# RMS norms of a transformer kernel: the high part is rounded from PSUM, the low part is formed from PSUM, and the plain copy is made last

## The chip, the cores and the metric

The kernel runs on the 8 cores of one Trainium2 chip. No core talks to another: each computes 128 of the 1,024 rows of the output. The metric is the device time in microseconds of the slowest core.

## The reference

Four layers, each an attention followed by a feed-forward net, on x of 2 x 512 x 128. Layers 0, 1 and 3 are cross attentions and small nets; most of the time goes to the net of layer 2, itself a decoder of four blocks (called layers l = 0 to 3 below) with causal attention and eight experts:

```python
def _rms(x, w):
    return x * jax.lax.rsqrt(jnp.mean(x * x, axis=-1, keepdims=True) + EPS) * w
for l in range(L):
    res = x
    h = _rms(x, ln1_w[l])
    h = _attention(h, wq[l], wk[l], wv[l], wo[l], cos, sin, causal_bias)
    x = jnp.clip(res + h, -100.0, 100.0)
    res = x
    h = _rms(x, ln2_w[l])
    h = _moe(h, wr[l], wg[l], wu[l], wd[l])
    x = jnp.clip(res + h, -100.0, 100.0)
```

## The kernel before

Every core holds the 512 rows of its batch and computes all of them up to the last decoder layer, where only its own 128 rows go on (the "own" tile). Rows are treated in two halves of 256, so that one half's attention can run beside the other half's experts.

The four engines are programmed by hand with semaphores. What each one does, and in which order, comes from one list: `transformer_steps()` (L109) gives every step a due time in slots of 2.3 us, the list is sorted by it, and each engine walks through it and issues the steps that are its own, in that order and with the waits that each step states. A step that waits holds up everything behind it on its engine.

A norm is `normed(slot, l, w, h)` (L120): w = 0 ahead of the attention, w = 1 ahead of the experts, h the half (2 is the own tile). Its steps are: DVE squares and sums (`rms_square`, L2017), POOL takes the reciprocal root (L968), DVE scales the rows (`rms_scale`, L2033), PE turns them into the PSUM bank (`features`, L1250), ACT applies the weight `ln_w` and evicts to `xnT` (`tokens_out`, L1607) and rounds `xnT` to fp32r in `x_high` (L1610), and DVE forms `x_low` = `xnT` - `x_high` (`tokens_low`, L2094). The three readers differ:

- The projections of queries and keys (`project`, L1258, by `three_passes`, L1023 to L1027) and the experts' first products (`expert_up`, L1378) use `x_high` and `x_low`.
- The values' projection (L1266), the router (`route`, L1370, matmul at L1375) and, for the own tile alone, the experts (`own_experts`, L1412, L1433) use `xnT`.
- On PE the router stands ahead of the half's first `expert_up`.

`features` takes one of two spare PSUM banks in turn (`take_spare`, L1014): whoever is next but one in the list of spare users waits for the step that `READER` names as the bank's reader, which is `tokens` here.

There are 16 norms. In the order of their start they are called norm 1 to norm 16: 1 (l 0, w 0, half 0), 2 (0, 0, 1), 3 (0, 1, 0), 4 (1, 0, 0), 5 (0, 1, 1), 6 (1, 1, 0), 7 (1, 0, 1), 8 (2, 0, 0), 9 (1, 1, 1), 10 (2, 1, 0), 11 (2, 0, 1), 12 (3, 0, 0), 13 (2, 1, 1), 14 (3, 0, 1), 15 (3, 0, own), 16 (3, 1, own). All tiles are 256 columns wide, those of norms 15 and 16 128.

Of the kernel before, what the change touches and what calls it, by code (L numbers as in the profile page):

```python
# [7 lines left out]
F32 = mybir.dt.float32  # L8
# [4 lines left out]
ALU = mybir.AluOpType  # L13
ACT = mybir.ActivationFunctionType
# [65 lines left out]
def half_cols(h):  # L80
    return slice(half_tiles(h)[0] * P, (half_tiles(h)[-1] + 1) * P)
# [27 lines left out]
def transformer_steps():  # L109
# [7 lines left out]
    def at(slot, part, *key):  # L117
        steps.append((slot, part, key))

    def normed(slot, l, w, h):  # L120
        at(slot, "square", l, w, h)
        at(slot + 0, "rsqrt", l, w, h)
        at(slot + 0.49, "scale", l, w, h)
        at(slot + 0.81, "features", l, w, h)
        at(slot + 1.2, "tokens", l, w, h)
        at(slot + 1.79, "tokens_low", l, w, h)

    def project(slot, l, g, h, j):
        at(slot, "project", l, g, h, j)
# [271 lines left out]
for part, key in STEPS:  # L401
# [4 lines left out]
READER = {"ln_features": "x_low", "maxima": "maxima_out", "context_turn": "context_features", "stage_out": "add",  # L406
          "ternary_up": "relu", "query2": "query2_out", "values2": "values2_out", "input3": "input3_out",
          "turn3": "turn3_out", "keys_values4": "keys_values4_out", "query4": "query4_low", "mean": "mean_scale",
          "features": "tokens", "project": "rotate", "wo": "add_attn", "route": "top",
          "context_scores": "context_probs", "spread": "place", "keys2": "keys2_out", "values_of2": "values_of2_out",  # L410
          "turn2": "turn2_out", "gate3": "silu3", "up3": "hidden3", "weights3": "weights3_out"}
IN_WIDE = ("context_scores", "spread", "keys2", "values_of2", "turn2", "gate3", "up3", "weights3")
# [14 lines left out]
def number(part, *key):  # L427
    return NUMBER[part, key]
# [6 lines left out]
def spare_bank(part, *key):  # L435
    return (4, 7)[TURN[part, key] % 2]
# [35 lines left out]
def transformer_program(nc, a, out):  # L472
    with ExitStack() as ctx:
# [8 lines left out]
        bank = [psum[:, i, :] for i in range(8)]  # L482
# [6 lines left out]
        xnT = sb("xnT", [P, (NT + 1) * P])  # L489
        x_high, x_low = (sb(f"x_{part}", [P, (NT + 1) * P], F32R) for part in ("high", "low"))  # L490
# [18 lines left out]
        ln_w = sb("ln_w", [P, 2, L])  # L509
# [19 lines left out]
        top = sb("top", [P, NT, NE])  # L529
# [135 lines left out]
        with ExitStack() as parts:  # L665
# [42 lines left out]
        projected, rotated, rope_done, high_ready, low_ready, v_ready = (  # L708
            sem(n) for n in ("projected", "rotated", "rope_done", "high_ready", "low_ready", "values_ready"))
# [16 lines left out]
        read_signal = {"x_low": early_low, "maxima_out": maxima_out, "context_features": ctx_oT_ready, "add": x_updated,  # L726
                       "relu": relu_done, "query2_out": q2_out, "values2_out": v2_out, "input3_out": xqT_ready,
                       "turn3_out": hqT_ready, "keys_values4_out": prepared_out, "query4_low": q4_low, "mean_scale": weights_dve,
                       "tokens": rms_xT, "rotate": rotated, "values_out": v_ready, "add_attn": attn_added, "top": lg_read,
                       "context_probs": ctx_exp, "place": placed, "keys2_out": prepared_out, "values_of2_out": prepared_out,  # L730
                       "turn2_out": t2_out, "silu3": silu3_done, "hidden3": hid_done, "weights3_out": wT_ready}

# [273 lines left out]
        def _(pe):  # L1006
# [251 lines left out]
            def project(l, g, h, j):  # L1258

                tiles = half_tiles(h)  # L1260
                to = take_spare("project", (l, g, h, j), HD * TPH if j == VALUES else len(tiles) * P)
                pe.wait_ge(xl_ready, number("tokens_low", l, 0, h))
                pe.wait_ge(awl_ready, number("aw_low", l, g))
                if j == VALUES:
                    for i, t in enumerate(tiles):
                        mm = pe.matmul(to[:, i * HD:(i + 1) * HD], xnT[:, tok(t)], aw[:, g, AW_V:AW_V + HD],  # L1266
                                       start=True, stop=True)
                else:
                    o = AW_K if j == KEYS else (j - 1) * P
                    mm = three_passes(to, (aw_high[:, g, o:o + P], aw_low[:, g, o:o + P]), half_cols(h))  # L1270
                mm.then_inc(projected, 1)
# [97 lines left out]

            def route(l, h):  # L1370
                to = take_spare("route", (l, h), len(half_tiles(h)) * NE)
                pe.wait_ge(rms_xT, number("tokens", l, 1, h))
                pe.wait_ge(ld_3, 80)
                for i, t in enumerate(half_tiles(h)):
                    mm = pe.matmul(to[:, i * NE:(i + 1) * NE], xnT[:, tok(t)], router[:, l, :], start=True, stop=True)  # L1375
                mm.then_inc(lg_full, 1)
# [162 lines left out]
        def _(act):  # L1539
# [62 lines left out]
            def tokens_out(l, w, h):  # L1602

                cols = half_cols(h)
                act.wait_ge(rms_tp, number("features", l, w, h))
                act.wait_ge(ld_3, 80)
                nc.scalar.activation(xnT[:, cols], bank[spare_bank("features", l, w, h)][:, 0:cols.stop - cols.start], ACT.Copy,  # L1607
                                     scale=ln_w[:, w, l:l + 1]).then_inc(rms_xT, 1)
                act.wait_ge(rms_xT, number("tokens", l, w, h))
                nc.scalar.copy(x_high[:, cols], xnT[:, cols]).then_inc(xh_ready, 1)  # L1610

            def attn_weights_high(l, g):
                act.wait_ge(ld_aw[g], 16 * (l + 1))
# [70 lines left out]
            for part, key in STEPS:  # L1684
# [55 lines left out]
                                         bias=l2bqk[:, 0:1]).then_inc(q4_high, 1)  # L1740
                elif part == "tokens":
                    tokens_out(*key)
                elif part == "aw_high":
                    attn_weights_high(*key)
                elif part == "w_high":
# [37 lines left out]
        def _(dve):  # L1783
# [307 lines left out]
            def tokens_low(l, w, h):  # L2091
                cols = half_cols(h)
                dve.wait_ge(xh_ready, number("tokens", l, w, h))
                nc.vector.tensor_tensor(x_low[:, cols], xnT[:, cols], x_high[:, cols].bitcast(F32),  # L2094
                                        ALU.subtract).then_inc(xl_ready, 1)

            def attn_weights_low(l, g):
                dve.wait_ge(awh_ready, number("aw_high", l, g))
# [380 lines left out]
```

## Time and profile before

| | us |
|---|---|
| time before, median of 3 runs (lowest, highest) | 867.24 (865.91, 868.92) |
| span of the profiled execution, slowest core (core 1); it has no other time on record | 862.6 |
| spans of the eight cores | 841.6 to 862.6 |
| PE busy | 704.7 |
| DVE busy | 533.8 |
| ACT busy | 350.3 |
| POOL busy | 282.3 |

The span runs from the first to the last instruction of the slowest core; it is 4.6 us under the median of the timed runs. A timeline row gives the start in us from the span's start, the duration in us, the engine (PE for matmuls, PEld for the weight loads that go before them), the line of the kernel, the operation, what it writes and reads, and in brackets how long the engine had been idle and who ended that.

### The profile page before, as it was taken

The numbers are of one execution on the slowest core, as the hardware profiler recorded it, in microseconds if no ns is written. First come the engines' busy times: TensorE is split into PE (matmuls) and PEld (weight loads), VectorE is DVE, ScalarE is ACT, GpSimd is POOL, SyncE is SP. The second block draws the span as 40 slices with busy tenths as digits, with TensorE's granted clock in tenths as the row PEclk, the third lists the DMA queues.
The fourth block names the chain that finished last, engine by engine and source line by source line (L and its number), as shares of the span: only waits on it lengthen the run. The fifth ranks groups of instructions, "written<-read, shape, count | busy, mean of one in ns | idle before, by whom it ended". The sixth has DMA issues, their size and how long they took to land.

```text
span 862.6 us, 13798 instructions; the slowest of 8 cores (841.6 to 862.6 us)
## 1 busy us (share of the span) xinstructions
PE 704.7 (82%) x4753; PEld 612.6 (71%) x4753; DVE 533.8 (62%) x1443; ACT 350.3 (41%) x759; POOL 282.3 (33%) x394
## 2 busy tenths in 40 slices
PE   0977488247869788999999899999989998699758
PEld 0766375226758777788899787898987887568747
DVE  2444854874586585876639867763888644663452
ACT  2123245022344444655335555643546532253221
POOL 6035541221355033736301455451035420341000
PEclk9998688657687897899899898999999999779869
DMA  7200000002041000000013000000400003600004
GB/s 204 77 2 1 0 1 1 0 1 80 1 132 40 2 12 12 18 5 2 25 43 105 22 12 12 1 26 1 147 13 22 11 2 97 221 1 1 2 1 150
DMA packets 13421, 32.44 MB, mean 38 GB/s; under 512 B 2932, under 2 KB 6158, under 8 KB 13224
## 3 DMA queue, kind: packets, MB, share of 16 engines
q1 hardware_dynamic: 13352, 31.54, 12.0%
q8 instruction: 40, 0.66, 0.3%
q14 instruction: 29, 0.24, 0.1%
HBM read 31.47 MB, written 0.07 MB: 37 GB/s over the span
## 4 chain that ended last, share of the span: by engine, by line
PE 57%; DVE 21%; issue 10%; POOL 7%; ACT 4%; DMA 1%; POOLq 0%; DVEq 0%; ACTq 0%
PE psum L1349 10%; PE psum L1296 4%; PE psum L1025 4%; PE psum L1407 3%; PE psum L1320 3%; PE psum L1027 3%; PE psum L1026 3%; PE psum L1327 3%; PE psum L1367 3%; DVE negmax L2149 2%; DVE q_parts L2137 2%; PE psum L1357 2%; POOL rot_cos L976 2%; PE psum L1433 1%; POOL rot_sin L975 1%
## 5 line engine op out<-in xcount | busy, mean ns | idle before, releaser
L1349 PEld LDWEIGHTS psum<-v_ones,probs_block 128*128 128x128 f32 x1088 | 153.7, 206 | 11.4 <-issue 0.5
L1349 PE MATMUL psum<-v_ones,probs_block 128*128 128x65 f32 x1088 | 146.8, 282 | 0.0
L1662 ACT ACTIVATE probs_block<-psum 128x512 f32<-128x512 f32 x136 | 81.1, 598 | 105.1 <-PE psum L1327 104.3
L2149 DVE TENSOR_REDUCE negmax<-psum 128x2 f32<-128x1024 f32 (+3 forms) x104 | 88.2, 850 | 45.2 <-PE psum L1301 30.8
L988 POOL TENSOR_TENSOR q_shift<-ident,negmax 64x256 fp32r<-64x256 f32 x104 | 67.0, 645 | 133.7 <-issue 77.1
L975 POOL TENSOR_TENSOR rot_sin<-rot_sin,rope 128x256 f32<-128x256 f32 x80 | 61.6, 771 | 95.4 <-DVE rot_sin L2122 93.9
L1296 PE MATMUL psum<-k_high,q_parts 128*128 128x512 f32 (+3 forms) x208 | 76.3, 428 | 10.3 <-DVE negmax L2149 5.8
L1327 PE MATMUL psum<-q_shift,k_low 128*128 128x512 f32 x136 | 71.4, 525 | 6.1 <-POOL q_shift L988 6.1
L1320 PE MATMUL psum<-q_parts,k_high 128*128 128x512 f32 x136 | 69.2, 509 | 0.0
L976 POOL TENSOR_TENSOR rot_cos<-rot_cos,rot_sin 128x256 f32<-128x256 f32 (+1 forms) x88 | 64.5, 733 | 6.9
L2137 DVE TENSOR_TENSOR q_parts<-rot_cos,q_parts 64x256 fp32r<-64x256 f32 (+1 forms) x112 | 59.3, 530 | 9.8 <-ACT q_parts L1654 7.5
L1025 PE MATMUL psum<-x_high,w_high 128*128 128x256 f32 x192 | 58.6, 305 | 0.3 <-issue 0.3
L968 POOL TENSOR_TENSOR rstd<-var_eps,half_power 128x2 f32<-128x2 f32 (+1 forms) x16 | 11.4, 712 | 140.6 <-DVE var_eps L2027 140.6
L1653 ACT CAST q_shift<-rot_cos 64x256 fp32r<-64x256 f32 (+1 forms) x112 | 43.6, 389 | 33.0 <-POOL rot_cos L976 31.8
L1407 PE MATMUL psum<-stream,hmo 128*128 128x128 f32 x384 | 51.6, 277 | 4.1 <-DVE hmo L2185 4.1
L1026 PE MATMUL psum<-x_high,w_low 128*128 128x256 f32 x192 | 55.0, 286 | 0.0
L1027 PE MATMUL psum<-x_low,w_high 128*128 128x256 f32 x192 | 54.8, 285 | 0.0
L1296 PEld LDWEIGHTS psum<-k_high,q_parts 128*128 128x128 f32 x208 | 44.8, 217 | 13.7 <-issue 9.3
L2121 DVE TENSOR_TENSOR rot_cos<-psum,rope 128x256 f32<-128x256 f32 x80 | 33.6, 420 | 33.6 <-PE psum L1027 32.8
L2185 DVE TENSOR_TENSOR hmo<-psum,sil 128x512 f32<-128x512 f32 x48 | 33.1, 689 | 28.1 <-ACT sil L1764 27.8
L1407 PEld LDWEIGHTS psum<-stream,hmo 128*128 128x128 f32 x384 | 46.8, 191 | 5.0 <-DVE hmo L2185 4.9
L1764 ACT ACTIVATE sil<-psum 128x512 f32<-128x512 f32 x48 | 28.7, 598 | 51.8 <-PE psum L1027 51.6
(356 smaller groups left out, 1664.1 us busy)
## 6 DMA issues: line engine op xcount, KB each, us to landing
stream<-in_expert_w SPq DMA_DIRECT2D x32, 384.0 KB, 3.3
stream<-in_expert_w SPq DMA_DIRECT2D x8, 768.0 KB, 6.5
aw<-in_attn_w SPq DMA_DIRECT2D x16, 224.0 KB, 2.6
wo_sb<-in_wo SPq DMA_DIRECT2D x4, 512.0 KB, 3.6
rope<-in_rope SPq DMA_DIRECT2D x1, 1024.0 KB, 6.4
nv_space<-in_nvw SPq DMA_DIRECT2D x1, 768.0 KB, 10.1
work<-in_l1wq SPq DMA_DIRECT2D x1, 512.0 KB
work<-in_l1wk SPq DMA_DIRECT2D x1, 512.0 KB
```

What stands on the lines that cost most here:

```text
L976: pool.tensor_tensor(to_c, to_c, to_s, ALU.add).then_inc(rope_done, 1)
L1025: pe.matmul(to, w[0], x_high[:, cols], start=True, stop=False)
L1026: pe.matmul(to, w[1], x_high[:, cols], start=False, stop=False)
L1027: return pe.matmul(to, w[0], x_low[:, cols], start=False, stop=True)
L1296: pe.matmul(to, q_parts[:, g, 2 * pair + e, query_cols_in_half(l, qt)], k_high[:, g, 0:n], start=e == 0 or not pair_in_bank(i), stop=False)
L1320: pe.matmul(to, k_high[:, g, tok(kb)], q, start=True, stop=False)
L1327: pe.matmul(to, k_low[:, g, tok(kb)], q_shift[:, g, :, query_cols_in_half(l, qt)], start=False, stop=True).then_inc(block_full, 1)
L1349: mm = pe.matmul(bank[5 + i % 2][:, h * VC:(h + 1) * VC], probs_block[:, b % PBUFS, tok(h)], v_ones[:, g, kb, :], start=first and h == 0, ...
L1407: mm = pe.matmul(bank[output_bank(l, h, e, n)][:, tok(t)], hmo[:, n % 2, c * HS + t * P:c * HS + (t + 1) * P], stream[:, e, 2 * FF2 + c * ...
L1662: nc.scalar.activation(probs_block[:, b % PBUFS, :], bank[2 + b % SBUFS], ACT.Exp).then_inc(block_exp, 1)
L2137: ins = nc.vector.tensor_tensor(head[other], rotary(rot_c, slot, l, h, j)[mine], head[mine].bitcast(F32), ALU.subtract)
L2149: nc.vector.tensor_reduce(negmax[:, i % 3, 2 * pair:2 * pair + 2], scores, AX.X, ALU.max, negate=True).then_inc(max_done, 1)
```

## The change

The step that ACT does first (`tokens`) now writes `x_high` straight from PSUM, weight applied and rounded. DVE's `tokens_low` computes PSUM x `ln_w` - `x_high` in one `scalar_tensor_tensor`. A new ACT step, `tokens_copy`, evicts the plain `xnT` from PSUM, after it has waited for `tokens_low`. The values' projection and the router wait for `tokens_copy`, and it is the step that frees the spare bank. The due time of `tokens_low` moves from 1.79 to 1.3 slots behind the norm's start, and `tokens_copy` is due at 1.36.

```diff
         at(slot + 1.2, "tokens", l, w, h)
-        at(slot + 1.79, "tokens_low", l, w, h)
+        at(slot + 1.3, "tokens_low", l, w, h)
+        at(slot + 1.36, "tokens_copy", l, w, h)
...
-          "features": "tokens", "project": "rotate", "wo": "add_attn", "route": "top",
+          "features": "tokens_copy", "project": "rotate", "wo": "add_attn", "route": "top",
...
                 pe.wait_ge(xl_ready, number("tokens_low", l, 0, h))
                 pe.wait_ge(awl_ready, number("aw_low", l, g))
                 if j == VALUES:
+                    pe.wait_ge(rms_xT, number("tokens_copy", l, 0, h))
...
                 to = take_spare("route", (l, h), len(half_tiles(h)) * NE)
-                pe.wait_ge(rms_xT, number("tokens", l, 1, h))
+                pe.wait_ge(rms_xT, number("tokens_copy", l, 1, h))
...
                 act.wait_ge(rms_tp, number("features", l, w, h))
                 act.wait_ge(ld_3, 80)
+                turned = bank[spare_bank("features", l, w, h)][:, 0:cols.stop - cols.start]
+                nc.scalar.activation(x_high[:, cols], turned, ACT.Copy, scale=ln_w[:, w, l:l + 1]).then_inc(xh_ready, 1)
+
+            def tokens_copy(l, w, h):
+
+                cols = half_cols(h)
+                act.wait_ge(xl_ready, number("tokens_low", l, w, h))
                 nc.scalar.activation(xnT[:, cols], bank[spare_bank("features", l, w, h)][:, 0:cols.stop - cols.start], ACT.Copy,
                                      scale=ln_w[:, w, l:l + 1]).then_inc(rms_xT, 1)
-                act.wait_ge(rms_xT, number("tokens", l, w, h))
-                nc.scalar.copy(x_high[:, cols], xnT[:, cols]).then_inc(xh_ready, 1)
...
                 dve.wait_ge(xh_ready, number("tokens", l, w, h))
-                nc.vector.tensor_tensor(x_low[:, cols], xnT[:, cols], x_high[:, cols].bitcast(F32),
-                                        ALU.subtract).then_inc(xl_ready, 1)
+                turned = bank[spare_bank("features", l, w, h)][:, 0:cols.stop - cols.start]
+                nc.vector.scalar_tensor_tensor(x_low[:, cols], turned, ln_w[:, w, l:l + 1], x_high[:, cols].bitcast(F32),
+                                               ALU.mult, ALU.subtract).then_inc(xl_ready, 1)
```

The order of PE, POOL and SP is the same instruction for instruction. ACT's and DVE's orders move around the norms; three places follow.

ACT at norm 6 (norm 10 is alike), before; `sil` is an expert's activation, `w_high` the rounded weights of an expert:

```order
279 L1764 ACTIVATE sil<-psum 128x512 x4
280 L1607 ACTIVATE xnT<-psum,ln_w 128x256
281 L1610 CAST x_high<-xnT 128x256
282 L1626 CAST w_high<-stream 128x512
283 L1764 ACTIVATE sil<-psum 128x512
```

and after:

```order
279 L1773 ACTIVATE sil<-psum 128x512 x4
280 L1610 ACTIVATE x_high<-psum,ln_w 128x256
281 L1633 CAST w_high<-stream 128x512
282 L1616 ACTIVATE xnT<-psum,ln_w 128x256
283 L1773 ACTIVATE sil<-psum 128x512
```

The eviction of `xnT` has moved from two places ahead of a `w_high` to just behind it, and both stand ahead of the next `sil`.

DVE at norm 4, before; the four `q_parts` are low parts of rotated queries, for which `rows` on PE waits, and `negmax` are row maxima:

```order
398 L2033 TENSOR_SCALAR xn<-y,rstd 128x128 x2
399 L2149 TENSOR_REDUCE negmax<-psum 128x2
400 L2137 TENSOR_TENSOR q_parts<-rot_cos,q_parts 64x256 x4
401 L2094 TENSOR_TENSOR x_low<-xnT,x_high 128x256
402 L2149 TENSOR_REDUCE negmax<-psum 128x2 x2
```

and after:

```order
398 L2042 TENSOR_SCALAR xn<-y,rstd 128x128 x2
399 L2159 TENSOR_REDUCE negmax<-psum 128x2
400 L2147 TENSOR_TENSOR q_parts<-rot_cos,q_parts 64x256 x2
401 L2104 SCALAR_TENSOR_TENSOR x_low<-psum,ln_w,x_high 128x256
402 L2147 TENSOR_TENSOR q_parts<-rot_cos,q_parts 64x256 x2
403 L2159 TENSOR_REDUCE negmax<-psum 128x2 x2
```

`x_low` now stands ahead of the last two `q_parts`.

DVE at norms 14 and 15, before; `y<-y,own_is` picks the own tile, and the squares and `var_eps` behind it begin norm 15:

```order
933 L2060 TENSOR_SCALAR y<-y,own_is 128x128
934 L2062 SCALAR_TENSOR_TENSOR y<-y,own_is 128x128 x3
935 L2023 SCALAR_TENSOR_TENSOR xn,sq_sum<-y 128x128
936 L2027 TENSOR_SCALAR var_eps<-sq_sum 128x1
937 L2094 TENSOR_TENSOR x_low<-xnT,x_high 128x256
```

and after:

```order
934 L2069 TENSOR_SCALAR y<-y,own_is 128x128
935 L2071 SCALAR_TENSOR_TENSOR y<-y,own_is 128x128 x3
936 L2104 SCALAR_TENSOR_TENSOR x_low<-psum,ln_w,x_high 128x256
937 L2032 SCALAR_TENSOR_TENSOR xn,sq_sum<-y 128x128
938 L2036 TENSOR_SCALAR var_eps<-sq_sum 128x1
```

Norm 14's `x_low` has gone ahead of norm 15's squares.

## Rows read from the trace of the kernel before

**Rows 1.** The page: engines' busy time, the clock by slice, the last chain

```profile
PE 704.7 (82%) x4753; PEld 612.6 (71%) x4753; DVE 533.8 (62%) x1443; ACT 350.3 (41%) x759; POOL 282.3 (33%) x394
...
PEclk9998688657687897899899898999999999779869
...
PE 57%; DVE 21%; issue 10%; POOL 7%; ACT 4%; DMA 1%; POOLq 0%; DVEq 0%; ACTq 0%
```

**Rows 2.** PE's waits in all: us in total, times, longest

```profile
PE psum L1025 <- DVE x_low L2094: 1.6, 1, 1.6
```

**Rows 3.** Groups by form: count, then us busy and mean ns

```profile
L2194 DVE SCALAR_TENSOR_TENSOR y<-psum,comb,y 128x128 f32<-128x128 f32 x96 | 28.9, 342 | 0.9 <-PE psum L1407 0.7
...
L1607 ACT ACTIVATE xnT<-psum,ln_w 128x256 f32<-128x256 f32 x14 | 6.6, 474 | 21.4 <-PE psum L1255 21.1
...
L1610 ACT CAST x_high<-xnT 128x256 fp32r<-128x256 f32 x14 | 5.7, 405 | 0.4
```

**Rows 4.** The makers of x_low, line by line: ns min/median/max

```profile
L2094 DVE TENSOR_TENSOR x_low<-xnT,x_high x16: 293/425/771, 224.7 to 806.3; 128x256 fp32r<-128x256 f32 x14, 128x128 fp32r<-128x128 f32 x2
L1809 DVE TENSOR_TENSOR x_low<-psum,x_high x8: 410/424/425, 20.3 to 210.4; 128x256 fp32r<-128x256 f32 x8
...
L2295 DVE SCALAR_TENSOR_TENSOR x_low<-psum,l2bqk,x_high x2: 478/478/478, 182.8 to 213.6; 128x256 fp32r<-128x256 f32 x2
```

**Rows 5.** Timeline at norm 3

```profile
293.10 0.47 ACT L1607 ACTIVATE xnT<-psum,ln_w 128x256 f32<-128x256 f32 x1 [5.62 <-PE psum L1255]
...
293.64 0.93 PEld L1375 LDWEIGHTS psum<-router,xnT 128*128 128x128 f32 x4 [0.98 <-issue]
...
294.04 0.42 DVE L2094 TENSOR_TENSOR x_low<-xnT,x_high 128x256 fp32r<-128x256 f32 x1 [0.59 <-ACT x_high L1610]
294.54 0.29 PEld L1025 LDWEIGHTS psum<-x_high,w_high 128*128 128x128 f32 x1
```

**Rows 6.** Timeline at norm 5

```profile
422.92 0.47 ACT L1607 ACTIVATE xnT<-psum,ln_w 128x256 f32<-128x256 f32 x1 [0.76 <-PE psum L1255]
...
423.46 0.52 PEld L1375 LDWEIGHTS psum<-router,xnT 128*128 128x128 f32 x4 [0.40 <-issue]
```

**Rows 7.** Timeline at norm 13

```profile
717.19 0.52 PEld L1375 LDWEIGHTS psum<-router,xnT 128*128 128x128 f32 x4 [0.82 <-issue]
...
718.09 0.28 PEld L1025 LDWEIGHTS psum<-x_high,w_high 128*128 128x128 f32 x1 [0.37 <-issue]
```

**Rows 8.** Timeline at norm 16

```profile
805.58 0.37 ACT L1607 ACTIVATE xnT<-psum,ln_w 128x128 f32<-128x128 f32 x1 [6.16 <-PE psum L1255]
...
806.01 0.30 PEld L1375 LDWEIGHTS psum<-router,xnT 128*128 128x128 f32 x2 [0.67 <-issue]
```

**Rows 9.** Timeline at norm 6 and 6 us behind it

```profile
451.84 0.61 ACT L1626 CAST w_high<-stream 128x512 fp32r<-128x512 f32 x1
...
452.08 0.53 PEld L1375 LDWEIGHTS psum<-router,xnT 128*128 128x128 f32 x4
...
452.39 0.60 ACT L1764 ACTIVATE sil<-psum 128x512 f32<-128x512 f32 x1
...
458.57 0.97 PEld L1407 LDWEIGHTS psum<-stream,hmo 128*128 128x128 f32 x8 [1.41 <-DVE hmo L2185]
```

**Rows 10.** Timeline at norm 4

```profile
330.10 0.47 ACT L1607 ACTIVATE xnT<-psum,ln_w 128x256 f32<-128x256 f32 x1
330.10 0.85 DVE L2137 TENSOR_TENSOR q_parts<-rot_cos,q_parts 64x256 fp32r<-64x256 f32 x2 [0.57 <-ACT q_parts L1654]
...
331.01 0.19 PEld L1296 LDWEIGHTS psum<-k_high,q_parts 128*128 128x128 f32 x1 [1.95 <-DVE q_parts L2137]
```

**Rows 11.** Timeline at norm 12

```profile
654.36 0.73 DVE L2094 TENSOR_TENSOR x_low<-xnT,x_high 128x256 fp32r<-128x256 f32 x1
...
654.50 0.19 PEld L1025 LDWEIGHTS psum<-x_high,aw_high 128*128 128x128 f32 x1
```

**Rows 12.** Timeline at norm 15

```profile
746.38 0.77 DVE L2094 TENSOR_TENSOR x_low<-xnT,x_high 128x128 fp32r<-128x128 f32 x1 [0.18 <-ACT x_high L1610]
```

More of the change, by code:

```diff
@@ L728, in transformer_program @@
                        "turn3_out": hqT_ready, "keys_values4_out": prepared_out, "query4_low": q4_low, "mean_scale": weights_dve,
-                       "tokens": rms_xT, "rotate": rotated, "values_out": v_ready, "add_attn": attn_added, "top": lg_read,
+                       "tokens_copy": rms_xT, "rotate": rotated, "values_out": v_ready, "add_attn": attn_added, "top": lg_read,
                        "context_probs": ctx_exp, "place": placed, "keys2_out": prepared_out, "values_of2_out": prepared_out,
@@ L1742, in _ @@
                     tokens_out(*key)
+                elif part == "tokens_copy":
+                    tokens_copy(*key)
                 elif part == "aw_high":
```

## The prediction

> **What bounds the kernel.** I read the page first. PE is busy for 82% of the span and makes up 57% of the chain that ended last, DVE 21%; ACT makes up 4% [rows 1]. So a step of ACT counts for nothing by its length, only where PE waits for it or for DVE behind it. Next the list of PE's waits: for `x_low`, which this change brings forward, PE waited once, for 1.6 us [rows 2]. Then the timelines around all 16 norms. What the reader is to see there is who follows the eviction on PE. At norms 3, 5 and 13 the router's weight load starts 0.07 us after `xnT` is written, so the eviction of `xnT`, not `x_low`, is what PE stands on [rows 5 to 7]; at norm 16 it starts 0.06 us after it [rows 8]; norm 9 looks like norm 5.
>
> **What a norm costs now and then.** Let T be the start of the first ACT step. Before: `xnT` is written at T+0.47 [rows 3], `x_high` at T+0.91 (0.03 hand-over, 0.41), and `x_low` ends at T+1.36, from 294.04 + 0.42 - 293.10 [rows 5]. After: `x_high` takes the form of the old `xnT` step, PSUM source with a scale, 0.47. The new `x_low` has no row of its own; the nearest is the `scalar_tensor_tensor` that makes an `x_low` from PSUM in the attention of stage 4, 0.478 against 0.425 for the old form [rows 4]; bounds are 0.42 and 0.77, the ends of the old form. With 0.04 of hand-over `x_low` ends at T+0.99, 0.37 earlier. `xnT` follows at T+0.99+0.04+0.47 = T+1.50, **1.03 later**. The change trades 0.37 where nearly nobody waits for 1.03 where PE waits.
>
> The rows bear on one more thing: the old `x_low`, with both inputs in SBUF, takes up to 0.771, those with one input in PSUM never over 0.425 and 0.478 [rows 4]. The Trainium skill's page SBUF — State Buffer, section Who interferes with whom, says that a VectorE instruction with two SBUF inputs contends with a GpSimd one that reads SBUF, and one with a single SBUF input does not. The trace agrees in those rows; it is the reason to expect no long `x_low` any more. Against the change stands VectorE: DVE Perf Modes, section on the TRN2 errata: a PSUM source has a fixed cost of 120 cycles against 58 of an SBUF source, so by an estimate from the page 0.065 us more per `x_low`, some 0.5 us more over the eight norms below. The trace disagrees with it: 0.424 from PSUM, 0.425 from SBUF, so the sum leaves that out.
>
> **Part by part.**
> - *Routers at norms 3, 5, 9*: PE's router load starts 1.03 later each, and everything behind it on PE is queued: `expert_up` at norm 3, a block of scores at 5 and 9. At norm 3 `x_low` is no help, since `up` starts where the router's loads end at 293.64 + 0.93 [rows 5]. 3 x 1.03 = +3.1. Bounds: 0 if a later wait swallows them, 1.3 each if the new `x_low` took 0.77.
> - *Norm 13*: the same 1.03, but the four loads take 0.52 there, and by 718.09 single loads are at 0.28, the slow clock [rows 7]. Moved to 718.22 they take 0.93 as in norm 3 [rows 5], so `up` starts at 719.15 for 718.09: +1.06. Were they still fast it would be 0.65.
> - *Norm 16*: tiles of 128. `x_high` 0.37, `x_low` 0.34 (the 128-column form from PSUM [rows 3]), `xnT` 0.37, two hand-overs of 0.04: T+1.16 for T+0.37, +0.79 [rows 8]. The own experts read `xnT` itself, so neither half is wanted here. Nothing hides it.
> - *Norms 6 and 10*: `w_high` comes between [rows 9], so `xnT` ends at T+0.48+0.03+0.61+0.03+0.48 = 452.64 and the router's load moves from 452.08 to 452.71, +0.63. But PE later waits 1.41 for `hmo` [rows 9], which hangs on ACT's queue (`sil`, `w_high`, two table loads). The `sil` moves from 452.39 to 452.67. PE's 0.63 vanishes in the 1.41 and ACT's +0.28 takes its place: 2 x 0.28 = +0.56.
> - *Norm 4*: `x_low` now stands ahead of two `q_parts` for which PE waits 1.95. It needs `x_high`, done at 330.57, ends at 331.09, and the two (0.85) end at 331.96 for 330.95: +1.02 [rows 10]. This `x_low` belongs to the next layer, and nobody needs it soon. Bounds: 0.5, if the two end in less, and 1.3.
> - *Norm 12*: the bank. The second projection behind `features` takes the same bank, and it is now freed by the copy. `x_low` cannot start before 654.36 (DVE is busy), ends at 654.84, the copy at 655.35; PE loads at 655.42 for 654.50: +0.92 [rows 11]. At norm 8 that projection comes well behind the copy: 0.
> - *Norms 14 and 15*: norm 14's `x_low` goes ahead of norm 15's squares, which puts norm 15 off by its 0.48 and a hand-over, less what PE had to spare: +0.49. Then norm 15's `x_low` starts 0.32 sooner behind T: no cast (0.405 for 256 columns [rows 3]; the eviction shrinks by 0.10 for 128 columns [rows 3, 8], so I take 0.30 by the same step) and a hand-over less. It takes 0.34 for 0.77 [rows 12], -0.43: together -0.26. If it still collides with POOL, +0.2. Here sits the one wait of [rows 2].
> - *Norms 1, 2, 7, 8, 11*: PE is busy with other work when the new times fall due. Norm 2's `x_low` goes ahead of one row maximum, up to 0.2; taken as 0. The values' projections wait for a copy that is long done.
> - POOL, SP and the DMAs are not moved. The number of instructions stays.
>
> Sum: 3.09 + 1.06 + 0.79 + 0.56 + 1.02 + 0.92 - 0.26 = **+7.2 us** on a span of 862.6. The median of the timed runs is 867.24, 4.6 over that span; I add the sum to it: **874.4 us**. A measurement of this kernel can tell about 0.3%, 2.6 us, from no change: 864.6 to 869.8.
>
> **Rivals.**
> 1. *Later waits swallow part.* Norm 6 shows how: a chain that does not pass through the delayed instruction ends last a few us on. For: DVE is 21% of the chain. Against: elsewhere the rows and maxima behind the delay start from PE. If the delays inside running attention (5, 9, 12) go and those at an idle PE stay (3, 4, 13, 16), and 6 and 10 with them: 7.2 - 2.06 - 0.92 = +4.2, 871.5; if 4, 6 and 10 go too, +2.6, 869.8.
> 2. *Faster: the early halves pay.* If the router and the bank had slack for the copy, each norm would give back 0.37, 16 x 0.37 = 5.9, and 0.4 at norm 15: 861. It decides at whether PE has 1.03 of other work ahead of the router. For it: norms 6, 7, 10, 11, where it has. Against: the 0.07 of [rows 5 to 7].
> 3. *The clock.* The granted clock falls to 6 or 8 tenths in many slices [rows 1], and four router loads take 0.93 at one level and 0.52 at the other [rows 5, 6]. A PE that idles 1 us longer may be granted less behind it. A slice of 21.6 us one tenth lower costs 2.2 us of PE time, times PE's 57% of the chain 1.2; three such slices: 7.2 + 3.7 = +10.9, 878.1.
> 4. *It does not do what it says*: the copy would not come last, or the waits would be met anyway. The printed order shows the copy behind `x_high` at all 16 norms, and its wait names DVE's step; only chance is left, and it would be 867.
>
> **Chances.** The sum as it stands 0.57; swallowed in part 0.20, of which 0.09 within 0.3%; the clock 0.15; faster 0.07; nothing 0.01. That makes slower 0.83, within 0.3% 0.10, faster 0.07. The range leaves out the faster case, half of what lies within 0.3% and the far end of the clock: 869.5 to 879.5.
>
> **What would show it.** In the changed profile: an `x_high` step from PSUM at 0.47, the `x_low` step near 0.48 and none near 0.77; the router's load at norms 3, 5, 9, 13 starting 1.5 to 1.6 behind T (1.2 at norm 16); at norm 4 PE's wait for `q_parts` near 3.0 in place of 1.95; at norm 12 a new wait of PE for an ACT step; at norms 6 and 10 the wait for `hmo` shortened from 1.41 to about 1.0. I am wrong if those waits stand there and the span is not some 7 us longer (rival 1), or if the mean clock of the core has fallen by over 0.005 (rival 3).

## The result and the profile after

The changed kernel takes 884.49 us (median; 884.11 us the fastest), the kernel before, measured beside it, 868.08 us: ratio **1.0203**, 95% interval 1.0123 to 1.0282. A median here is over all executions of a kernel, while ratios and intervals leave out the slow ones, in which the cores of a die run at a lower clock (one of the four took 921.19 us). The forecast was 874.4 us with a range of 869.5 to 879.5. The direction was right and the size was not: +16.4 us in place of +7.2.

The page of the changed kernel, its slowest core (core 0, span 883.0 us). The rows answer to [rows 1]:

```profile
PE 724.5 (82%) x4753; PEld 631.8 (72%) x4753; DVE 534.2 (61%) x1443; ACT 351.6 (40%) x759; POOL 283.1 (32%) x394
...
PEclk9988788657878897799799798978999988577768
...
PE 60%; DVE 20%; issue 9%; POOL 6%; ACT 4%; POOLq 0%; DVEq 0%; ACTq 0%
```

PE executes the same 4753 matmuls in 724.5 us for 704.7 (core 1 before): 20 us more for the same work. DVE, ACT and POOL each stay within 1.5 us. An engine whose work has not changed and that is busy longer runs slower, and PE's chain share goes from 57% to 60%. The cores' mean clock says so too, here those of core 1, which was the slowest before:

```profile
core 1: 862.6 us, clock 0.873
```

```profile
core 1: 880.0 us, clock 0.841
```

The first is the kernel before, the second the changed one. Over the eight cores the clock lay between 0.873 and 0.897 and now lies between 0.841 and 0.876.

**The steps by themselves came as forecast.** The groups of the changed kernel by form, then the line of `x_low` with min/median/max, against [rows 3, 4]:

```profile
L2104 DVE SCALAR_TENSOR_TENSOR x_low<-psum,ln_w,x_high 128x256 fp32r<-128x256 f32 x14 | 6.8, 482 | 6.8 <-ACT x_high L1610 6.7
L1616 ACT ACTIVATE xnT<-psum,ln_w 128x256 f32<-128x256 f32 x14 | 6.6, 475 | 7.7 <-DVE x_low L2104 7.6
L1610 ACT ACTIVATE x_high<-psum,ln_w 128x256 fp32r<-128x256 f32 x14 | 6.6, 474 | 21.9 <-PE psum L1256 21.7
```

```profile
L2104 DVE SCALAR_TENSOR_TENSOR x_low<-psum,ln_w,x_high x16: 351/484/485, 221.2 to 818.6; 128x256 fp32r<-128x256 f32 x14, 128x128 fp32r<-128x128 f32 x2
```

`x_high` takes 0.474, `x_low` 0.482 with 0.485 as its longest, where the old one reached 0.771. Norms 3, 9, 13 and 16 on core 1, each with the ACT step that starts the norm and the router's load, against [rows 5, 7, 8]:

```profile
290.24 0.47 ACT L1610 ACTIVATE x_high<-psum,ln_w 128x256 fp32r<-128x256 f32 x1 [5.36 <-PE psum L1256]
...
291.81 0.93 PEld L1377 LDWEIGHTS psum<-router,xnT 128*128 128x128 f32 x4 [1.85 <-issue]
...
583.69 0.47 ACT L1610 ACTIVATE x_high<-psum,ln_w 128x256 fp32r<-128x256 f32 x1 [0.75 <-PE psum L1256]
...
585.26 0.93 PEld L1377 LDWEIGHTS psum<-router,xnT 128*128 128x128 f32 x4 [1.42 <-issue]
...
722.55 0.47 ACT L1610 ACTIVATE x_high<-psum,ln_w 128x256 fp32r<-128x256 f32 x1 [5.63 <-PE psum L1256]
...
724.12 0.93 PEld L1377 LDWEIGHTS psum<-router,xnT 128*128 128x128 f32 x4 [2.01 <-issue]
...
818.20 0.37 ACT L1610 ACTIVATE x_high<-psum,ln_w 128x128 fp32r<-128x128 f32 x1 [6.64 <-PE psum L1256]
...
819.42 0.50 PEld L1377 LDWEIGHTS psum<-router,xnT 128*128 128x128 f32 x2 [1.56 <-issue]
```

Three times the load starts 1.57 us behind T, and 1.22 at norm 16: the forecast's 1.5 to 1.6 and 1.2. The number to stop at is another: the four loads of norm 9 take 0.93 here. What they took before is in the timeline of the kernel before, core 1, two rows of norm 9:

```profile
583.70 0.47 ACT L1607 ACTIVATE xnT<-psum,ln_w 128x256 f32<-128x256 f32 x1 [0.76 <-PE psum L1255]
...
584.24 0.52 PEld L1375 LDWEIGHTS psum<-router,xnT 128*128 128x128 f32 x4 [0.39 <-issue]
```

**Where the time went.** On core 1 both kernels start norm 9 at 583.25 us, so what follows can be laid side by side. The stretch from norm 9 to norm 10 in windows, first the kernel before, then the changed one (columns: window, its length, busy us and instructions of PE, PEld, DVE, ACT, POOL, then PEclk, DMA share, GB/s):

```profile
583.25:585.00 1.75, 1.47 (x11) 1.23 (x11) 1.19 (x4) 0.88 (x2) 0.46 (x1) 0.97 0.00 0
585.00:588.40 3.40, 3.40 (x16) 3.10 (x15) 1.26 (x12) 0.74 (x2) 0.00 (x0) 0.51 0.00 0
588.40:592.00 3.60, 3.60 (x27) 3.11 (x26) 2.89 (x11) 1.52 (x4) 1.24 (x2) 1.00 0.00 0
...
583.25:608.51 25.26, 24.52 (x187) 22.91 (x188) 11.69 (x46) 8.90 (x17) 2.38 (x4) 0.93 0.09 25
```

```profile
583.25:586.00 2.75, 1.43 (x10) 1.33 (x10) 1.22 (x3) 0.95 (x2) 0.46 (x1) 0.83 0.00 0
586.00:590.00 4.00, 4.00 (x18) 3.51 (x17) 1.28 (x11) 0.74 (x2) 0.00 (x0) 0.50 0.00 0
590.00:594.00 4.00, 4.00 (x16) 3.41 (x16) 2.55 (x9) 0.93 (x3) 1.23 (x2) 0.50 0.00 0
594.00:598.00 4.00, 4.00 (x17) 3.41 (x17) 0.61 (x2) 1.22 (x3) 0.00 (x0) 0.50 0.00 0
598.00:602.00 4.00, 3.54 (x30) 3.31 (x29) 1.22 (x4) 1.09 (x3) 0.00 (x0) 0.91 0.00 0
...
583.25:613.90 30.65, 28.88 (x187) 26.86 (x188) 11.75 (x46) 8.98 (x17) 2.38 (x4) 0.78 0.09 22
```

The same 187 matmuls, 25.26 us before and 30.65 after: +5.39 where the sum had +1.03. PE was at 1.2 GHz (0.50) for some 3.4 us before, and for at least 12 us after. It was fully busy in the windows at 0.50: PE waits for nobody there, the work runs at half speed. All of core 1 as a table; the starts are those of the `features` matmuls in each timeline, the clock that of the windows between them:

| stretch, core 1 | before us (clock) | after us (clock) | longer by | the sum had |
|---|---|---|---|---|
| norm 3 to 4 | 34.85 (0.92) | 37.01 (0.91) | 2.16 | 1.03 |
| norm 4 to 5 | 95.22 (0.89) | 95.03 (0.89) | -0.19 | 1.02 |
| norm 5 to 6 | 28.13 (0.82) | 29.15 (0.82) | 1.02 | 1.03 |
| norm 6 to 9 | 132.65 | 132.27 | -0.38 | 0.28 |
| norm 9 to 10 | 25.26 (0.93) | 30.65 (0.78) | 5.39 | 1.03 |
| norm 10 to 13 | 107.69 | 107.95 | 0.26 | 1.20 |
| norm 13 to 14 | 26.03 (0.93) | 28.88 (0.76) | 2.85 | 1.06 |
| norm 14 to 16 | 63.01 (0.79) | 66.99 (0.69) | 3.98 | -0.26 |
| norm 16 to the end | 57.36 (0.84) | 62.28 (0.71) | 4.92 | 0.79 |

They add up to +20.0; core 1 reached norm 3 2.6 us earlier than before, so its span is +17.4. Where the clock of a stretch is the same (norm 5 to 6), the sum is met to a hundredth. Where it falls (9, 13, and everything behind 14), the stretch grows by 2.9 to 5.4 us for terms of -0.26 to 1.06. Norm 3 to 4 grew by twice its term at nearly the same clock on this core, on the mean of the eight by 1.1 us.

One profiled execution of one core can mislead, so here is the same for all eight cores, mean us of a stretch:

| kernel | 3 to 4 | 4 to 5 | 5 to 6 | 9 to 10 | 13 to 14 | 16 to next stage | mean span |
|---|---|---|---|---|---|---|---|
| before | 35.6 | 90.1 | 25.3 | 24.2 | 26.4 | 17.8 | 850.5 |
| after | 36.7 | 94.8 | 29.2 | 30.1 | 27.8 | 19.4 | 872.8 |
| `wait_only` | 36.9 | 93.3 | 29.9 | 29.9 | 28.0 | 19.1 | 872.9 |
| `copy_first` | 35.6 | 90.4 | 25.9 | 24.4 | 27.1 | 18.0 | 855.4 |
| `fill` | 36.0 | 95.1 | 24.7 | 24.8 | 28.0 | 18.9 | 864.1 |
| `before_fill` | 36.6 | 92.4 | 24.5 | 24.5 | 26.5 | 18.7 | 855.7 |
| `w1_only` | 37.1 | 91.2 | 28.5 | 29.9 | 27.3 | 19.0 | 864.7 |
| `w0_only` | 35.4 | 95.8 | 25.5 | 24.4 | 27.7 | 17.9 | 862.2 |
| `router_late` | 36.8 | 95.3 | 23.9 | 23.9 | 28.7 | 19.7 | 864.2 |
| `fill_more` | 35.4 | 96.4 | 24.6 | 24.6 | 26.0 | 19.0 | 861.4 |
| `warm` | 34.8 | 94.3 | 23.8 | 23.8 | 26.2 | 17.9 | 854.6 |
| `norm9_only` | 35.7 | 91.4 | 25.0 | 29.1 | 27.3 | 18.0 | 862.9 |
| `w0_late` | 36.9 | 90.9 | 28.9 | 29.0 | 28.6 | 19.3 | 866.6 |

The last column is not to be compared down the rows: each row is one execution, they come from different chips, and the profiled one of the kernel before, at 850.5, was a quick one (the 15 on the chip of `copy_first` that its ratio uses have mean spans of 853.9 to 859.0). The two stretches in running attention, 5 to 6 and 9 to 10, carry the most, 9.8 us together; 4 to 5, with 4.7, is taken up at the end. From norm 9 to 10 the eight cores need 23.6 to 25.3 us before and 29.2 to 30.7 after. The shorter value is a core that keeps its clock, from the kernel before, core 3:

```profile
568.40:592.00 23.60, 22.85 (x187) 21.45 (x188) 11.64 (x46) 8.91 (x17) 2.37 (x4) 1.00 0.10 32
```

### The profile page after: what moved, and what is told of

Read it like the earlier page. It is cut to its first block, busy times and chain, and to the rows that moved or that the text cites. A ratio compares the mean times of both kernels' runs of the same rounds, so it can differ in the third digit from the quotient of the medians.

```text
span 883.0 us, 13831 instructions; the slowest of 8 cores (863.9 to 883.0 us)
## 1 busy us (share of the span) xinstructions
PE 724.5 (82%) x4753; PEld 631.8 (72%) x4753; DVE 534.2 (61%) x1443; ACT 351.6 (40%) x759; POOL 283.1 (32%) x394
## 4 chain that ended last, share of the span: by engine, by line
PE 60%; DVE 20%; issue 9%; POOL 6%; ACT 4%; POOLq 0%; DVEq 0%; ACTq 0%
PE psum L1351 11%; PE psum L1298 4%; PE psum L1026 4%; PE psum L1322 4%; PE psum L1409 3%; PE psum L1329 3%; PE psum L1027 3%; PE psum L1028 3%; PE psum L1369 3%; PE psum L1435 3%; DVE negmax L2159 2%; DVE q_parts L2147 2%; PE psum L1359 2%; PE psum L1423 1%; PE psum L1103 1%
## 5 line engine op out<-in xcount | busy, mean ns | idle before, releaser
L1351 PEld LDWEIGHTS psum<-v_ones,probs_block 128*128 128x128 f32 x1088 | 160.3, 214 | 12.2 <-issue 0.4
L1351 PE MATMUL psum<-v_ones,probs_block 128*128 128x65 f32 x1088 | 152.4, 289 | 0.0
L2159 DVE TENSOR_REDUCE negmax<-psum 128x2 f32<-128x1024 f32 (+3 forms) x104 | 88.2, 850 | 49.0 <-PE psum L1303 30.1
L976 POOL TENSOR_TENSOR rot_sin<-rot_sin,rope 128x256 f32<-128x256 f32 x80 | 61.4, 768 | 94.5 <-DVE rot_sin L2132 92.9
L1329 PE MATMUL psum<-q_shift,k_low 128*128 128x512 f32 x136 | 74.2, 546 | 6.1 <-POOL q_shift L989 6.1
L1322 PE MATMUL psum<-q_parts,k_high 128*128 128x512 f32 x136 | 72.3, 531 | 0.0
L1660 ACT CAST q_shift<-rot_cos 64x256 fp32r<-64x256 f32 (+1 forms) x112 | 43.6, 389 | 31.8 <-POOL rot_cos L977 30.8
L1773 ACT ACTIVATE sil<-psum 128x512 f32<-128x512 f32 x48 | 28.7, 598 | 50.7 <-PE psum L1028 50.5
```

What stands on the lines that cost most here:

```text
L1322: pe.matmul(to, k_high[:, g, tok(kb)], q, start=True, stop=False)
L1329: pe.matmul(to, k_low[:, g, tok(kb)], q_shift[:, g, :, query_cols_in_half(l, qt)], start=False, stop=True).then_inc(block_full, 1)
L1351: mm = pe.matmul(bank[5 + i % 2][:, h * VC:(h + 1) * VC], probs_block[:, b % PBUFS, tok(h)], v_ones[:, g, kb, :], start=first and h == 0, ...
L2159: nc.vector.tensor_reduce(negmax[:, i % 3, 2 * pair:2 * pair + 2], scores, AX.X, ALU.max, negate=True).then_inc(max_done, 1)
```

## The experiments

Two theories stood after the result. A: PE idles about 1 us longer ahead of the router, and it is this wait, with the clock that the wait brings down, that costs. B: it is the new steps, their PSUM sources, or the bank that is held longer. The runs went to three chips, with medians of the kernel before of 868.07 us (`copy_first`, `wait_only`, `fill`, `w0_late`), 870.67 (`norm9_only`, `w0_only`, `router_late`, `warm`) and 861.6 (`w1_only`, `before_fill`, `fill_more`); a ratio is always to the kernel before on the same chip.

### copy_first

The new steps, but the copy comes first again and the router waits for it alone; `x_low` frees the bank:

```diff
...
-                act.wait_ge(rms_xT, number("tokens", l, w, h))
-                nc.scalar.copy(x_high[:, cols], xnT[:, cols]).then_inc(xh_ready, 1)
+                turned = bank[spare_bank("features", l, w, h)][:, 0:cols.stop - cols.start]
+                nc.scalar.activation(x_high[:, cols], turned, ACT.Copy, scale=ln_w[:, w, l:l + 1]).then_inc(xh_ready, 1)
...
-                nc.vector.tensor_tensor(x_low[:, cols], xnT[:, cols], x_high[:, cols].bitcast(F32),
-                                        ALU.subtract).then_inc(xl_ready, 1)
+                nc.vector.scalar_tensor_tensor(x_low[:, cols], turned, ln_w[:, w, l:l + 1], x_high[:, cols].bitcast(F32),
+                                               ALU.mult, ALU.subtract).then_inc(xl_ready, 1)
```

> The changed kernel with the plain copy first again: ACT evicts xnT from PSUM, then rounds x_high from PSUM, DVE forms x_low from PSUM; due times as before. Theory A (the late copy costs the time, directly and through the clock): ratio to before 0.995 to 1.005, stretch from norm 9 to norm 10 on core 1 near 25.3 us, not 30.6. Theory B (reading PSUM three times is what costs): ratio stays over 1.01.

Measured: 863.94 us, 0.9987 (0.9959 to 1.0015). The steps and their sources cost nothing that this can tell, and the bank is held until `x_low` has ended here too; only the order is left. B falls.

### wait_only

The kernel before with one line more: the router also waits for `x_low`, as if the copy came behind it.

```diff
                 pe.wait_ge(rms_xT, number("tokens", l, 1, h))
+                pe.wait_ge(xl_ready, number("tokens_low", l, 1, h))
```

> The kernel before, with one wait more: the router also waits for x_low, so it starts some 0.9 us later at norms 3, 5, 9, 13, 16. Theory A: most of the loss comes back with no other part of the change, ratio 1.010 to 1.020, stretch from norm 9 to norm 10 near 30 us with a clock near 0.8. Theory B, or losses mainly from norms 4, 12, 14 and 15: ratio 1.002 to 1.006.

Measured: 883.7 us, 1.021 (1.0127 to 1.0292), at the upper edge of what was expected. The whole loss, with every step of the old kernel. Norm 9 to 10 of core 1:

```profile
578.70:607.90 29.20, 27.36 (x187) 25.64 (x188) 11.80 (x46) 8.91 (x17) 2.42 (x4) 0.82 0.09 26
```

One of its eight cores kept its clock all the same, core 5:

```profile
572.27:596.94 24.67, 22.87 (x188) 21.46 (x188) 11.79 (x46) 8.91 (x17) 2.39 (x4) 1.00 0.10 30
```

That is 1.0 us over the 23.6 of an undisturbed core, the lateness and nothing else. Five profiles have a late router at norm 9 and no filling (after, `wait_only`, `w1_only`, `norm9_only`, `w0_late`): of their 40 readings from norm 9 to 10, four are such ones (24.6 to 24.8) and 36 lie at 27.6 to 31.7. So the late router makes the low clock very likely here, and not certain.

### fill

The changed kernel, and six 128x128 matmuls of no use ahead of the wait of each half's router, so that PE works while it would wait (their results go to columns of the bank that nobody reads):

```diff
+                if h != OWN_HALF:
+                    spare = bank[spare_bank("route", l, h)]
+                    for _ in range(6):
+                        pe.matmul(spare[:, 256:384], ident[:, :], ident[:, :], start=True, stop=True)
                 pe.wait_ge(rms_xT, number("tokens_copy", l, 1, h))
```

> The changed kernel, with six 128x128 matmuls of the unit matrix on PE ahead of the router's wait at the six half norms (w = 1), into unused columns. PE is busy while it waits, the waits themselves stay. Theory A with the clock as the greater part: ratio 1.005 to 1.012, stretch from norm 9 to 10 near 26.5 us at a clock over 0.9. If the clock has nothing to do with the idle time: ratio as the changed kernel, 1.02.

Measured: 870.3 us, 1.0044 (1.0012 to 1.0076). That is a little under the expected 1.005. More work on the engine that bounds the kernel takes some 14 of the 17.6 us away (1.0203 less 1.0044, of 868). That holds for the slowest core; the mean span of the eight cores, over the executions that the ratios use, shows less of a gain: 863.9 us in `fill` for 856.1 in the kernel before, a ratio of 1.009, where `wait_only` has 1.019. Core 1 from norm 9 to 10:

```profile
577.90:602.80 24.90, 24.44 (x200) 23.09 (x200) 11.93 (x46) 8.98 (x17) 2.39 (x4) 0.99 0.11 31
```

Thirteen matmul records more, and 5.75 us less than the 30.65 of the changed kernel.

### before_fill

Does filling help in any case? The same six in the kernel before.

```diff
+                if h != OWN_HALF:
+                    spare = bank[spare_bank("route", l, h)]
+                    for _ in range(6):
+                        pe.matmul(spare[:, 256:384], ident[:, :], ident[:, :], start=True, stop=True)
                 pe.wait_ge(rms_xT, number("tokens", l, 1, h))
```

> The kernel before with six 128x128 matmuls ahead of each half's wait of the router, as in fill. They end about 1.0 us behind the point at which the router starts in the kernel before, so the router is as late as in the changed kernel, and PE does not idle. Theory A: the lateness alone costs little, 1.000 to 1.008, near fill's 1.004. Rival B: the lateness itself is what costs: 1.015 to 1.021. Rival C: filling lifts the clock in any case, also where nothing was lost: under 0.997.

Measured: 866.34 us, 1.0042 (1.0018 to 1.0065). Norm 9 on core 1, PE's loads, and its stretch to norm 10:

```profile
576.27 0.20 PEld L1255 LDWEIGHTS psum<-ident,xn 128*128 128x128 f32 x2 [0.92 <-issue]
...
576.81 1.43 PEld L1375 LDWEIGHTS psum<-ident 128*128 128x128 f32 x12
578.15 0.53 PEld L1379 LDWEIGHTS psum<-router,xnT 128*128 128x128 f32 x4
```

```profile
576.30:600.80 24.50, 24.05 (x200) 22.75 (x201) 11.80 (x46) 8.91 (x17) 2.39 (x4) 1.00 0.11 29
```

The router loads 1.88 us behind the transposes' load, for 1.02 before and 2.04 in the changed kernel: nearly as late as there. PE has not idled, the clock is 1.00, and the stretch is 24.5 on all eight cores (24.4 to 24.5): 0.9 more than the undisturbed 23.6. This is what lateness costs by itself, and the term 1.03 of the forecast was sound. Over the six halves the ratio gives 3.6 us (1.6 to 5.6). Rival C wanted a ratio under 0.997: the filling does bring the three cores at 28.1 between norms 5 and 6 down to 24.5, but the lateness outweighs that, so C falls as well.

### router_late

The changed kernel, with the router of norms 5 and 9 one slot later in the order, behind a block of scores and what hangs on it:

```diff
+        if h == 1 and l < 2:
+            slot += 1.0
         at(slot, "route", l, h)
```

> The changed kernel with the router of norms 5 and 9 one slot later, so PE does a block of scores, its values and two rows of scores ahead of it and no longer waits for the copy. Theory A: the stretch from norm 9 to norm 10 near 24 to 25.5 us, ratio 1.008 to 1.014. If the stretch stays at 30 us, it is not the router's wait that costs it.

Measured: 870.5 us, 1.002 (0.9997 to 1.0043), better than was expected. Core 1:

```profile
581.80:605.50 23.70, 22.69 (x187) 21.42 (x188) 11.17 (x46) 8.77 (x17) 2.41 (x4) 1.00 0.10 27
```

The copy still comes last; PE simply has other work ahead of the router. Two norms of sixteen bring back about 1.8% of 2.0% (on the mean span of the cores the ratio is 1.005). The two norms weigh more than core 1's profile alone would say, since norm 5 had lost its clock there already before (28.13 us); on five of the other cores it had not (23.6 us).

### norm9_only, w0_only, w1_only

The new form at some norms, the old one at the rest, by a test in the four functions that the change touches:

```diff
+def new_form(l, w, h):
+    return (l, w, h) == (1, 1, 1)
```

For `w0_only` the test is `w == 0`, for `w1_only` `w == 1`.

> The kernel before with the changed form at norm 9 alone. Theory A (one late router at this place holds the clock low): the stretch from norm 9 to norm 10 takes 29 to 31 us on most cores in place of 23.6 to 25.3, and the ratio is 1.004 to 1.008, several times the 1.03 us of the wait. Theory D (the clock of that stretch falls because of what the earlier norms did): the stretch stays at 24 to 26 us, ratio 1.000 to 1.002.

Measured: 875.79 us, 1.0071 (1.0019 to 1.0122). One norm costs 6.2 us, a third of the loss. Six of the eight cores need 29 us or more from norm 9 to 10, the other two 24.8 and 27.6. Core 1:

```profile
582.80:612.40 29.60, 27.80 (x188) 26.04 (x189) 11.97 (x46) 8.98 (x17) 2.41 (x4) 0.81 0.08 23
```

> The changed form at the norms ahead of the attention (w = 0), the old one at w = 1: no late router. By my sum this holds norms 4, 12, 14 and 15: +1.0, +0.9 and -0.3, so +1.7 us, ratio 1.000 to 1.004. If the difference of w0_late to the change is real, norm 4 or 14 drives the clock as well, and the ratio is 1.004 to 1.008.

Measured: 873.62 us, 1.0016 (0.9978 to 1.0054).

> The changed kernel with the new order at the norms with w=1 alone (2, 3, 5, 6, 9, 10, 13 and the own half of layer 3, norm 16), the old one at w=0. The router waits only for w=1. Theory A (an idle PE ahead of the router, and the clock that is granted behind it): all of the loss is here, 880 to 886, 1.015 to 1.021, with the stretch from norm 9 to norm 10 above 28 us on the cores where it is 25 before. Rival (the two kinds of norm share the loss): at or under 1.010.

Measured: 875.95 us, 1.017 (1.0124 to 1.0216), norm 9 to 10 at 29.1 to 30.8 us on all cores. (Norm 2 has w=0 and is not among them; seven norms are.) The two shares, 1.7% and 0.2%, make 1.9% of the 2.0%: the loss is at the norms with a router. The bank at norm 12 and `x_low` at norm 4, 1.94 us of the forecast, stand among the other nine, whose whole is 1.4 us and not to be told from nothing (-1.9 to 4.7).

### w0_late

The changed kernel with the old due times at the norms with w=0:

```diff
-        at(slot + 1.3, "tokens_low", l, w, h)
-        at(slot + 1.36, "tokens_copy", l, w, h)
+        at(slot + (1.3 if w else 1.79), "tokens_low", l, w, h)
+        at(slot + (1.36 if w else 1.85), "tokens_copy", l, w, h)
```

> The changed kernel with the due times of before (1.79, the copy at 1.85) for the norms ahead of the attention: DVE's order at norms 4 and 14 is as before, the w = 1 norms are as in the change. If the reordering costs its 1.0 at norm 4 and 0.5 at norm 15: 1 to 2 us less than the changed kernel, ratio 1.017 to 1.020. If the early x_low at norm 4 drives the clock too: ratio under 1.015.

Measured: 879.69 us, 1.0159 (1.009 to 1.0229). Against 1.0203 (1.0123 to 1.0282) the intervals overlap, so the run does not settle what the due times are worth. It does show that most of the loss is there without them.

### fill_more and warm

`fill_more` is `fill` with ten such matmuls ahead of the features' wait at norms 3 and 13, where PE stands for over 3 us. `warm` is `copy_first` with those ten and with two, not six, ahead of each half's router:

```diff
+                if (l, w, h) in ((0, 1, 0), (2, 1, 1)):
+                    for _ in range(10):
+                        pe.matmul(to[:, 0:P], ident[:, :], ident[:, :], start=True, stop=True)
                 pe.wait_ge(rms_xn, number("scale", l, w, h))
```

> fill, and ten more such matmuls ahead of the features' wait at norms 3 and 13 (as in warm). Theory A: norm 13's idle time is filled too, so the stretch from norm 13 to norm 14 comes back from 28.9 toward 26 us: 0.996 to 1.002. Rival: the waits ahead of features have nothing to do with it: 1.004 as fill.

Measured: 865.73 us, 1.0039 (1.0021 to 1.0058). The step is there and the sum is not: from norm 13 to 14 the mean of the cores goes from 28.0 in `fill` to 26.0, but the ratio stays that of `fill`. Between norms 4 and 5, 1.3 of it stand again (96.4 for 95.1); whether that is where it goes, one profile does not settle.

> copy_first with ten unit-matrix matmuls ahead of PE's wait for the scaled rows at norms 3 and 13 and two ahead of each router's wait. If idle PE ahead of these costs clock in the kernel before as well: 2 to 6 us under copy_first, ratio 0.990 to 0.997. If not, ratio as copy_first, 0.998, or a little over it.

Measured: 862.54 us, **0.9922** (0.9894 to 0.9951): faster than both kernels. Its stretches from 5 to 6 and from 9 to 10 stand at 23.8 on average, where the kernel before has 25.3 and 24.2, with three cores at 28.1 and at 25.2 to 25.3. So the kernel before was already paying for short waits, and this is the smaller repair: fill, without being late.

## Why the prediction was wrong

- **Which way, and the place of the delay: right.** The router's load stood 1.57 us behind T, 1.22 at norm 16; `x_high` took 0.474, `x_low` 0.482. No long `x_low` was left, and norm 15's took 0.35 (the least of L2104) for 0.77 [rows 12]. The Trainium skill's page SBUF — State Buffer, section Who interferes with whom, says that a VectorE instruction with at most one SBUF input does not contend with GpSimd; the trace agrees, as far as two of the sixteen places on core 1 go in which POOL worked beside it (0.484 and 0.351 us). The new step is 0.057 longer than the old one's 0.425; the form without a scale takes 0.424 from PSUM [rows 4], so it looks like the form and not the source, though no run parts the two. The 0.065 more for a PSUM source, estimated from the Trainium skill's page VectorE: DVE Perf Modes, section on the TRN2 errata, would be 1.0 us over sixteen norms; `copy_first`, at 0.9987 with an interval to 1.0015, leaves room for it and does not show it.
- **The sum of the delays: the right places, mostly the right sizes.** `fill` takes away PE's idle time ahead of six routers and leaves the delays: it costs 3.8 us (1.0 to 6.6) on the slowest core and 7.8 on the mean of the eight, for the +7.2 of the sum. The clock is not the same as before in all of its stretches, so this is no closer a test than that. The routers' terms hold: `before_fill` shows 0.9 for 1.03. The others:
  - *Norms 6 and 10*, +0.28 each, did not come. PE's wait for `hmo` is 0.52 and not 1.0, and its end is where it was:

```profile
458.58 0.97 PEld L1409 LDWEIGHTS psum<-stream,hmo 128*128 128x128 f32 x8 [0.52 <-DVE hmo L2195]
```

  In [rows 9] this load starts at 458.57 with norm 6 at 450.60, here with norm 6 at 450.98: 0.37 less from norm to load. ACT's next `sil` starts 1.82 behind the transposes for 1.79 before, so only 0.03 of the 0.28 is there: the forecast added up the whole durations of ACT's steps, and in the timeline each starts before the one ahead of it has ended (`w_high` 0.37 behind an `x_high` of 0.48). The stretch from 6 to 7 is 17.3 us for 17.7 on the mean of the cores.
  - *Norm 4*, +1.02, came at that place, on most cores as 0.8. On core 1 PE's wait grew only from 1.95 [rows 10] to 2.16 and not to 3.0:

```profile
328.84 0.47 ACT L1610 ACTIVATE x_high<-psum,ln_w 128x256 fp32r<-128x256 f32 x1
329.35 0.48 DVE L2104 SCALAR_TENSOR_TENSOR x_low<-psum,ln_w,x_high 128x256 fp32r<-128x256 f32 x1 [0.62 <-ACT x_high L1610]
329.86 0.85 DVE L2147 TENSOR_TENSOR q_parts<-rot_cos,q_parts 64x256 fp32r<-64x256 f32 x2
...
330.77 0.19 PEld L1298 LDWEIGHTS psum<-k_high,q_parts 128*128 128x128 f32 x1 [2.16 <-DVE q_parts L2147]
```

  But core 1 was the odd one before: its ACT step of norm 4 came 2.85 behind the transposes, that of the other seven 2.04, and after the change core 1 is among those with 2.04. Like must be laid beside like. Core 0 before and after, both at 2.04, and core 7 after, at 2.85:

```profile
331.32 0.19 PEld L1296 LDWEIGHTS psum<-k_high,q_parts 128*128 128x128 f32 x1 [1.36 <-DVE q_parts L2137]
```

```profile
333.63 0.19 PEld L1298 LDWEIGHTS psum<-k_high,q_parts 128*128 128x128 f32 x1 [2.17 <-DVE q_parts L2147]
```

```profile
335.30 0.19 PEld L1298 LDWEIGHTS psum<-k_high,q_parts 128*128 128x128 f32 x1 [2.98 <-DVE q_parts L2147]
```

  So PE's wait goes from 1.36 to 2.17 where ACT comes at 2.04, and from 1.95 to 2.98 where it comes at 2.85, which is the case that the forecast read: its 3.0, to 0.02.
  - *Norm 12*, +0.92, was right where the clock is full, and the changed kernel has no such core. On core 0 of `w0_only`, at a clock of 1.00, the load comes 3.00 behind the transposes' matmul for 2.10 in the kernel before (652.40 to 654.50), and PE stands for ACT's copy:

```profile
649.93 0.41 PE L1266 MATMUL psum<-ident,xn 128*128 128x128 f32 x2
...
652.93 0.19 PEld L1036 LDWEIGHTS psum<-x_high,aw_high 128*128 128x128 f32 x1 [0.85 <-ACT xnT L1631]
```

  In the changed kernel all eight cores are at 0.50 to 0.63 between these two rows, and PE reaches the load behind the copy's end, with no wait. Core 1 from the transposes' load to this one:

```profile
657.27:660.78 3.51, 3.51 (x18) 3.02 (x19) 3.08 (x7) 1.58 (x4) 1.52 (x2) 0.59 0.00 0
```

  PE is busy in all of the 3.51 us, for 2.13 before. What makes it longer is the clock, and the wait that the forecast named is hidden by it.
- **The clock: here the prediction failed.** It was rival 3, with a chance of 0.15 and a size of 3.7 us, and the sum as it stood had 0.57. Its sentence *"A PE that idles 1 us longer may be granted less behind it"* is what happened: the mean clock of core 1 fell by 0.032, where 0.005 was the mark. The step that failed is that the sum put nothing for what the delays do to the clock, and that the rival put too little. What each slice costs was of the right size: 0.032 over 40 slices is 12.8 slices lowered by one tenth, at 1.2 us an estimate of some 15 us, where core 1's span grew by 10.2 more than the sum. What was wrong is the count: *"three such slices"* had no row behind it. It is about 13: at norm 9 the longer wait was followed by 12 us at 1.2 GHz, at norms 5 and 9 nearly every core was met by it, and the clock behind norm 14 fell too (0.79 to 0.69).
- **The trace of before had the sign of it.** From norm 5 to 6 the eight cores ran the same code, five of them in 23.6 us and three in 28.1. The prediction read one core. A stretch of equal work with two lengths on two cores, and a clock of 1.00 on the one and 0.82 on the other, was the price of a lost clock, there to read in the kernel before.
- **Rivals 1, 2 and 4.** Later waits did swallow the routers' delay at norms 6 and 10, and its 0.28 besides; the total hid it. The early halves paid nowhere that a run can tell: `w0_only` has them at nine norms without a router and gains nothing (1.0016). The change did what it said.

What stays open: the stretch from norm 4 to 5. It comes in two lengths as well. In the seven profiles that keep the old place of `x_low` at norm 4 (before, `wait_only`, `copy_first`, `before_fill`, `w1_only`, `norm9_only`, `w0_late`), 34 of 56 cores need 91.0 us or less and the others 92.9 to 95.8; in the five with the new place (after, `w0_only`, `fill`, `router_late`, `fill_more`) none of 40 needs less than 93.1. This points to norm 4, where PE's wait has grown from 1.36 to 2.17: `w0_late` against the changed kernel, 90.9 for 94.8 on the mean, differs in these due times alone. But `warm`, with the old place and a filled wait at norm 3, has 93.6 to 95.1, and `w0_only`'s 95.8 does not appear in its ratio of 1.0016, so the price is not shown. Nor is it settled why norm 16's stretch stays at 19.0 in `fill_more`, whose own half is not filled.

## What to carry to other kernels

Before adding a wait to the engine that bounds a kernel, price it twice: the time itself, and the same stretch at the lower clock, read from a core on which it happened to run slow. Ask for every wait of PE what else could stand ahead of it; moving the router behind one block at two norms gave back nearly all of a 2% loss with no other edit. Read such a wait on all cores: at norm 4 and at norm 12 the one core that was read was in a state that the others, or the changed kernel, were not in. Where nothing could be moved, a few useless matmuls ahead of the wait were cheaper here than the wait (1.0203 to 1.0044), and with too many of them PE is late by itself (six: +0.4%; two, with the copy first and ten ahead of two long waits: -0.8%).

## What the runs showed of the hardware

- A wait of PE that grew from 0.39 to 1.42 us (norm 9) was followed by at least 12 us at 0.50 of the full clock where 3.4 had followed before, with PE fully busy throughout. The fall need not come with the wait: in `wait_only`, core 1, the router's loads behind it still take 0.52, and single loads are at 0.33 for 0.19 only 3 us later:

```profile
580.78 0.52 PEld L1376 LDWEIGHTS psum<-router,xnT 128*128 128x128 f32 x4 [1.45 <-issue]
...
583.86 0.33 PEld L1296 LDWEIGHTS psum<-k_high,q_parts 128*128 128x128 f32 x1
```

- The length of a stretch of fixed work comes in groups, not in a spread. Of the 104 readings from norm 9 to 10 (13 profiles, 8 cores) none lies between 25.3 and 27.6, and none between 29.6 and 30.4.
- A DVE step with one input in PSUM and one in SBUF (0.482 us at 128x256) took at most 0.485 in all of its sixteen places on core 1, also in the one of norm 12, where POOL works beside it; with both in SBUF it took 0.73 there and reached 0.771 at norm 15 [rows 11, 12]:

```profile
658.10 1.60 POOL L989 TENSOR_TENSOR q_shift<-ident,negmax 64x256 fp32r<-64x256 f32 x2 [1.46 <-DVE negmax L2159]
...
659.25 0.48 DVE L2104 SCALAR_TENSOR_TENSOR x_low<-psum,ln_w,x_high 128x256 fp32r<-128x256 f32 x1
```
